# Marking the chosen experts: a VectorE compare of its own, or a compare inside the product with the exponentials

**Trace summary.** The page is one execution under the profiler, slowest core; times in us unless marked ns, Lnnn a source line. Parts: engine busy times, 40 slices in busy tenths (PEclk is TensorE's granted clock), DMA queues, the critical chain, the costliest instruction groups (busy, mean ns, idle before and its releaser), DMA issues.

```text
span 113.7 us, 2510 instructions
## 1 busy us (share of the span) xinstructions
PE 105.1 (92%) x816; PEld 102.4 (90%) x816; DVE 86.5 (76%) x278; ACT 62.3 (55%) x157; POOL 70.8 (62%) x141
## 2 busy tenths in 40 slices
PE   6999627989999997999999999999999999999990
PEld 6689517989999996999999999999999999999990
DVE  6569799699999789985928999939536989456531
ACT  4149999999688963549775209233512452035400
POOL 4028789885873997399998485498119442283700
PEclk9999995589999999999999999999999999999999
DMA  1699994000000910000007300020171103820002
GB/s 35 183 321 343 337 376 132 3 6 0 3 0 14 317 46 0 3 0 6 0 3 233 135 3 6 0 92 0 55 305 66 49 3 99 275 92 0 0 0 92
DMA packets 8158, 10.33 MB, mean 91 GB/s; under 512 B 1936, under 2 KB 6544, under 8 KB 8144
## 3 DMA queue, kind: packets, MB, share of 16 engines
q1 hardware_dynamic: 7776, 10.13, 27.0%
q10 hardware_dynamic: 368, 0.04, 0.2%
HBM read 9.09 MB, written 1.08 MB: 89 GB/s over the span
## 4 chain that ended last, share of the span: by engine, by line
PE 78%; POOL 8%; ACT 5%; DVE 4%; issue 3%; POOLq 0%
PE ps_h L1405 21%; PE ps_u L1405 21%; PE ps_y L1433 20%; PE ps_u L1277 4%; PE ps_a L1433 3%; PE ps_c L1351 3%; ACT qkT L578 2%; PE ps_b L1334 2%; DVE chosen L1093 1%; PE ps_a L1322 1%; PE ps_c L1293 1%; PE ps_h L1286 1%; PE ps_h L1371 1%; ACT scores L592 1%; POOL var L371 1%
## 5 line engine op out<-in xcount | busy, mean ns | idle before, releaser
L453 POOL TENSOR_TENSOR gc<-prod,weights 128x512 f32<-128x512 f32 x16 | 25.9, 1637 | 16.6 <-DMA weights<-gates 9.3
L703 ACT ACTIVATE sil<-ps_h 128x512 f32<-128x512 f32 (+1 forms) x20 | 10.9, 550 | 15.9 <-PE ps_h L1405 15.7
L714 ACT ACTIVATE g_hi<-gc 128x512 fp32r<-128x512 f32 x16 | 10.1, 629 | 17.0 <-POOL gc L453 17.0
L1433 PE MATMUL ps_y<-dn_hi,g_hi 128*128 128x256 f32 x63 | 17.9, 284 | 0.0
L1433 PE MATMUL ps_y<-dn_hi,g_lo 128*128 128x256 f32 x63 | 17.7, 281 | 0.0
L1433 PE MATMUL ps_y<-dn_lo,g_hi 128*128 128x256 f32 x63 | 17.7, 280 | 0.0
L1138 DVE TENSOR_TENSOR g_lo<-gc,g_hi 128x512 fp32r<-128x512 f32 x16 | 14.0, 872 | 3.2 <-ACT g_hi L714 3.2
L1405 PE MATMUL ps_h<-z_hi,up_hi 128*128 128x256 f32 x70 | 14.8, 292 | 0.7 <-DVE prod L1126 0.7
L1277 PE MATMUL ps_u<-ones 128*128 128x128 f32 x72 | 13.3, 335 | 1.0 <-POOL ones L458 1.0
L1405 PE MATMUL ps_h<-z_lo,up_hi 128*128 128x256 f32 x70 | 14.1, 282 | 0.0
L1405 PE MATMUL ps_u<-z_hi,up_hi 128*128 128x256 f32 x70 | 14.0, 281 | 0.0
(11 more groups left out here) (211 smaller groups left out, 256.5 us busy)
## 6 DMA issues: line engine op xcount, KB each, us to landing
weights<-gates SPq DMA_DIRECT2D x8, 512.0 KB, 4.8
x_sb<-in_x SPq DMA_DIRECT2D x4, 256.0 KB, 5.7
up_raw<-in_w1t SPq DMA_DIRECT2D x4, 256.0 KB, 5.9
up_raw<-in_w3t SPq DMA_DIRECT2D x4, 256.0 KB, 6.0
dn_raw<-in_w2t SPq DMA_DIRECT2D x4, 256.0 KB, 6.3
out_x<-fin SPq DMA_DIRECT2D x3, 256.0 KB, 2.1
out_x<-fin SPq DMA_DIRECT2D x2, 128.0 KB, 1.7
ctx_sb<-in_ctxT SPq DMA_DIRECT2D x1, 192.0 KB, 3.6
```

The source lines that it names most:

```text
L453: nc.gpsimd.tensor_tensor(gc[k % 2][:, :].rearrange("p (n t q) -> p n t q", n=2, t=T), prod[s][:, :].rearrange("p (n t q) -> p n t q", n=2 ...
L703: nc.scalar.activation(sil[i % 2][:, :w], ps_h[i % 2][:, :w], ACT.Silu).then_inc(silu_ready, 1)
L714: nc.scalar.activation(g_hi[s][:, :], src[:, :], ACT.Copy).then_inc(ghi0_ready if s == 0 else ghi_ready, 1)
L1433: last = nc.tensor.matmul(dst[:, t * D:(t + 1) * D], g[s][:, tok], w[:, e, :], start=(s == 0 and first and m == 0), stop=(s == SLOTS - 1 a ...
```

**Starting point.**

- runs: 114.24, 115.0, 116.1 us
- median: 115.0 us
- the profiled execution's own time: 115.52 us
- its span, first to last instruction: 113.7 us
- outside of the span: 1.8 us
- mean granted TensorE clock: 0.970
- busy: PE / PEld / DVE / ACT / POOL: 105.1 / 102.4 / 86.5 / 62.3 / 70.8 us
- the chain that ended last: PE / POOL / ACT / DVE: 78% / 8% / 5% / 4% of the span

**Task.**

```
x = x + xattn(ctx, layernorm(x))
    Q, K = ctx @ Wq.T, ctx @ Wk.T;  sim = Q K^T / (sqrt(16) * 4)
    A = sigmoid(sim) where sim is among the row's 76 largest, else 0;  A = (A + A^T) / 2
    xattn = (1 - gamma) * layernorm(x) + gamma * A
x = x + ffn(layernorm(x))                 # z = layernorm(x), 1024 tokens in all
    scores = softmax(z @ gate_w.T)        # 8 experts
    weights, idx = top_k(scores, 2)       # not normalised again
    y = sum over the 2 chosen experts e: weight_e * (silu(z @ w1[e].T) * (z @ w3[e].T)) @ w2[e].T
    + the shared expert (silu(z @ ws1.T) * (z @ ws3.T)) @ ws2.T
```

**Patch.** The tile `chosen` and the compare that filled it go. The product with the exponentials compares instead: `rest <= LOWEST` is 1 where `match_replace` has put `LOWEST`, and 0 elsewhere. `route_a` ends with `match_replace`, which increments a new semaphore `rest_ready`; DVE no longer waits at the end of `route_a`, neither for `match_replace` nor for a compare. `route_b` waits for `rest_ready` ahead of the product, which is now a scalar_tensor_tensor in place of a tensor_tensor. The order of calls on all engines stays. There are four batches, so four compares go.

```diff
-        chosen = sb("chosen", [P, T, E])
...
+        rest_ready = sem("rest_ready")
...
                 for t in range(T):
                     last = nc.vector.match_replace(out=rest[:, t, :], in_to_replace=take[:, t, :],
                                                    in_values=lgx[:, t, :], imm_value=LOWEST)
-                link(last)
-                link(nc.vector.tensor_tensor(chosen[:, :, :], lgx[:, :, 0:E], rest[:, :, 0:E], ALU.not_equal))
+                last.then_inc(rest_ready, 1)
...
-                nc.vector.tensor_tensor(exc[:, :, :], ex[:, :, :], chosen[:, :, :], ALU.mult)
+                dve.wait_ge(rest_ready, b + 1)
+                nc.vector.scalar_tensor_tensor(exc[:, :, :], rest[:, :, 0:E], LOWEST, ex[:, :, :],
+                                               ALU.is_le, ALU.mult)
```

**Outcome.** The changed kernel takes 113.84 us (median of 6 runs, 113.62 to 113.99); the kernel before, run again beside it, 115.48 us (6 runs, 114.24 to 116.1).

A forecast was written before the change was run, and what follows sets the result against it. TensorE was taken to bound the kernel: 115.52 us minus 0.97 (hole), minus 0 to 0.1 (late `low_g(3, 3)`), plus 0.05 (form and wait) gave 114.5 to 114.6; as a median 114.1 us, range 113.3 to 115.5.

The forecast's parts named there:

- What bounds the kernel: From 44 to 111.6 us TensorE is busy 67.14 of 67.60 us, so VectorE work counts only where TensorE waits.
- The size of the hole: TensorE's idle place at `up(1, 0)`, behind the batch 1 compare: closing it gains 0.9 to 1.0 us, taken as 0.97.
- The late `low_g(3, 3)`: Near the end TensorE's matmul waits for it and then runs slower: about 0.1 us lost, which may go.
- the sum: 115.52 us minus 0.97, minus 0 to 0.1, plus 0.05: 114.5 to 114.6 us for the profiled execution.
- Does the wait pass on?: Whether GpSimd's product holds `gate_values(0, 3)` instead: costed at nothing; as a rival, 115.0 us, chance 0.07.
- The form of the product: `exc` in `route_b` as scalar_tensor_tensor instead of tensor_tensor: 176 against 166 ns, 10 ns four times.
- The race in the last routing: Batch 3, `th_below` against `gate(2, 3)`, 0.06 us apart; if GpSimd comes first, `th_below` is held: 114.3 us, chance 0.18.
- the likeliest way: The case with the hole closed and `ex`, not `th_below`, held in batch 3: 114.0 to 114.1 us, chance 0.55.
- The end of the chain: The last-weights chain to `low_g(3, 3)` must also come 0.97 us earlier; it moves 1.27, leaving 0.3 us to spare.
- the hole is not in the runs that count: Rival: in timed runs the batch 1 compare starts before GpSimd's product, so no hole: 115.0 us, chance 0.12.

**Why the prediction was right.**

**What bounds the kernel** held. TensorE is dense from 28 us on, and the only wait that the change could remove was the one at `up(1, 0)`. The kernel with the compare folded in batch 1 alone has the whole of the gain in the stretch, so of the 0.9 us (an estimate, three times 0.3 us) that VectorE no longer spends in the other batches none comes out at the end directly.

**The size of the hole.** I had 0.97 us from the spacing of matmuls (0.91 and 0.08), rather than the 0.74 us that the view gives as idle. From batch 1's logits to `transpose_masked(2)` TensorE's chain is 0.97 us shorter (10.23 against 11.20 us), so the spacing was the right thing to read. The late `low_g(3, 3)` gave the rest: 1.09 us in all, where the sum had 0.97, up to 0.1, and 0.05 lost.

**Does the wait pass on?** It did not, as read from one instruction that had run beside the second product. `gate_values(0, 3)` moved from 2.80 to 1.08 us after the logits, 1.72 us, where I had 1.6 to 1.7.

**The form of the product.** Here a term was mis-sized, without effect. The estimate was 0.17 to 0.18 us. By tile, the changed kernel has:

```profile
L1105 DVE SCALAR_TENSOR_TENSOR exc<-rest,ex x4: 163/166/166, 32.8 to 89.4; 128x16 f32<-128x16 f32 x4
```

166 ns, as the tensor_tensor had, not 176. The difference between the two rows that I compared was not one of form: in the kernel with the compare moved, `exc` as tensor_tensor takes 174 ns behind a linked instruction.

**The race in the last routing** went the likeliest way, but not for the reason that I gave (timelines of VectorE, GpSimd and ScalarE, the place of the earlier trace rows):

```profile
85.91 0.48 DVE L1086 TENSOR_TENSOR lgd<-lgx,lg 128x16 f32<-128x16 f32 x1
...
86.80 0.68 DVE L1139 TENSOR_TENSOR g_lo<-gc,g_hi 128x512 fp32r<-128x512 f32 x1
87.64 0.17 DVE L1097 TENSOR_SCALAR th_below<-th 128x16 f32<-128x16 f32 x1 [0.16 <-ACT th L720]
...
88.14 1.17 DVE L1099 SCALAR_TENSOR_TENSOR ex<-th,th_below 128x16 f32<-128x16 f32 x1
...
89.84 0.68 DVE L1139 TENSOR_TENSOR g_lo<-gc,g_hi 128x512 fp32r<-128x512 f32 x1
...
83.16 3.20 POOL L453 TENSOR_TENSOR gc<-prod,weights 128x512 f32<-128x512 f32 x2 [4.90 <-DMA weights<-gates]
87.65 1.62 POOL L453 TENSOR_TENSOR gc<-prod,weights 128x512 f32<-128x512 f32 x1 [1.29 <-DVE g_lo L1139]
...
86.39 0.63 ACT L714 ACTIVATE g_hi<-gc 128x512 fp32r<-128x512 f32 x1 [0.96 <-POOL gc L453]
86.93 0.58 ACT L703 ACTIVATE sil<-ps_h 128x512 f32<-128x512 f32 x1
87.41 0.20 ACT L720 ACTIVATE th<-lgd 128x16 f32<-128x16 f32 x1
```

In the kernel before, the two rows that count are:

```profile
87.53 0.67 DVE L1086 TENSOR_TENSOR lgd<-lgx,lg 128x16 f32<-128x16 f32 x1
...
84.98 3.18 POOL L453 TENSOR_TENSOR gc<-prod,weights 128x512 f32<-128x512 f32 x2 [5.07 <-DMA weights<-gates]
```

VectorE did have to wait for `th`, 0.16 us, and `th_below` then started 0.01 us ahead of `gate(2, 3)`; the prediction had 0.06. It ran in 0.17 us, and `ex` was held instead, 1.17 us where it was 1.44 before. `low_g(2, 2)` came 2.16 us earlier, 1.53 without the 0.63 of the early start, where I had 1.27.

I had tied `th` and `route_a(3)` to TensorE's logits. They hang on GpSimd's `gate(2, 2)`, the second product of the pairs above, which ended at 88.16 us before and ends at 86.36 us now. `lgd`, the subtraction in `route_a(3)`, has two SBUF inputs and is itself held: in all fourteen profiles it ends 0.02 to 0.04 us behind `gate(2, 2)`, after 0.48 to 1.02 us instead of 0.17. ScalarE starts `g_hi` of the same product there, then a `silu`, then `th`, which starts 1.04 to 1.05 us behind the product in all fourteen. The product ended 1.80 us earlier, 1.17 without the early start, and not 0.97; `lgd` ended 1.18 us earlier with it. With the 0.32 us that `route_a(3)` saved behind `lgd` (0.41 us to `low_g(2, 1)` instead of 0.73) this makes the 1.50 us by which `low_g(2, 1)` moved (88.93 to 86.80, less 0.63). So the near tie is fixed by the order of work behind one event and not by chance: in all eight profiles without a compare at the end of `route_a(3)`, `gate(2, 3)` starts 1.29 to 1.30 us behind `gate(2, 2)`, `th_below` 0.00 to 0.01 us ahead of it, and it lasts 0.17 to 0.18 us. That it falls on the good side was luck as far as the prediction goes; its sum for this margin was built on the wrong event.

**The end of the chain** (the place of the earlier trace rows):

```profile
103.96 2.10 DVE L1139 TENSOR_TENSOR g_lo<-gc,g_hi 128x512 fp32r<-128x512 f32 x1 [0.15 <-ACT g_hi L714]
...
106.30 0.28 PE L1434 MATMUL ps_a<-dn_hi,g_lo 128*128 128x256 f32 x1
106.42 0.28 PE L1434 MATMUL ps_y<-dn_hi,g_hi 128*128 128x256 f32 x1
```

`low_g(3, 3)` ends at 106.06 us and TensorE takes it at 106.42, without a delay. In the kernel before, where TensorE took it as soon as it could, 0.15 us lay between the two (107.90 and 108.05 us). So about 0.2 us of the 0.36 are to spare, where the prediction had 0.3. The kernel with the moved compare had none: 0.15 us there too.

**The numbers.** I gave 114.1 us; it is 113.84. The gain is larger in the medians (1.6 us) than in the stretch (1.1 us) or the ratio (1.2 us), because the kernel before was slower in its next runs: over the 6 runs its median is 115.48, not 115.0. I had scaled the sum from the profiled execution's 115.52 us down to the median of three runs; that half us of correction was scatter. Without it the sum gives 114.5 to 114.6 us, farther from both sets of the changed kernel (113.84 and 114.17 us), so part of the hit is luck. The rival that the hole is not in the runs that count is refuted for both profiles of the kernel before, and the other three kernels that keep the compare and both engines' order have it too; executions without a profile show only their time. But its doubt had a point: the collision's length depends on a lag that was 0.01 and 0.12 us in these two, and a lag below zero, as GpSimd's delay made it, removes it altogether.

**What to carry to other kernels.**

A small VectorE instruction with two SBUF inputs costs its 0.17 us where no long GpSimd product is running, and up to the rest of that product, 1.7 us here, where one is: look in the trace for small operations with a maximum far above their median, and see what TensorE waits for behind them. Fold it, move it, or let GpSimd start later, the cheapest first: each closed the hole here in the profile, and an instruction with one input in the same place did not open one. Size a hole of TensorE by the spacing of its matmuls, not by the idle time, and compare profiles from an event behind which the change begins, since the runs scatter by more than the gain.

**What the runs showed of the hardware that I had not expected.**

The pace of the matmuls of `down` depends on where tiles lie in SBUF. Moving the tiles from `exc` on by 32 bytes made 48 matmuls take 5.46 us instead of 5.68; 64 and 96 bytes made it 5.70 and 5.76, all at a granted clock of 1.00. It is 4% on `down` alone and 0.75 us of the stretch, two thirds of what the change gave there, and the addition of a tile of 8 bytes is enough for it. This also means that an experiment that adds a tile has two effects; the two kernels here that did so looked 0.30 and 0.63 us better in the stretch than their edit was.
